# Quantised keys and values of a causal attention layer: keys rounded ahead of the values, key scale moved into the turning matmul

**Profile.** How to read it: one execution, slowest core, us unless ns; L and a number is a source line. 1 busy time by engine, 2 the same in 40 slices (tenths; PEclk the granted TensorE clock), 3 DMA queues, 4 the chain that set the end, 5 groups by cost and what they waited for, 6 DMA issues and landing times.

```text
span 472.9 us, 8651 instructions
## 1 busy us (share of the span) xinstructions
PE 388.4 (82%) x3394; PEld 323.4 (68%) x3394; DVE 332.8 (70%) x758; ACT 204.0 (43%) x364; POOL 188.3 (40%) x184
## 2 busy tenths in 40 slices
PE   1888788889869799972736889989899999999993
PEld 1666566779737687851515777679688778878882
DVE  6479897998747574678897866773767888844435
ACT  3246566547443333341090533341643554644430
POOL 2023344144425566523076055557107534740122
PEclk9998998999978999996756989999899999999998
DMA  8401120101423324000000000012000000000001
GB/s 329 165 24 60 27 63 24 42 2 40 184 81 144 111 95 96 1 0 1 0 0 1 0 1 2 0 60 98 0 2 3 0 1 1 0 2 0 1 2 44
DMA packets 6376, 20.23 MB, mean 43 GB/s; under 512 B 953, under 2 KB 1209, under 8 KB 6081
## 3 DMA queue, kind: packets, MB, share of 16 engines
q1 hardware_dynamic: 6336, 19.70, 12.2%
HBM read 19.13 MB, written 0.56 MB: 42 GB/s over the span
## 4 chain that ended last, share of the span: by engine, by line
PE 49%; DVE 29%; POOL 10%; issue 6%; ACT 5%; DMA 1%; DVEq 0%; POOLq 0%; ACTq 0%
PE ps L1239 9%; PE ps L187 6%; PE ps L188 5%; PE ps L181 4%; PE ps L183 3%; PE ps L819 3%; PE ps L182 3%; PE ps L959 3%; PE ps L929 3%; POOL stg L322 2%; DVE den L1365 2%; PE ps L1014 2%; PE ps L845 2%; DVE mx L1357 2%; DVE prob L1359 2%
## 5 line engine op out<-in xcount | busy, mean ns | idle before, releaser
L1239 PEld LDWEIGHTS ps<-q1s,hid 128*128 128x128 f32 (+1 forms) x512 | 63.8, 190 | 9.0 <-issue 4.5
L1239 PE MATMUL ps<-q1s,hid 128*128 128x128 f32 (+1 forms) x512 | 66.5, 277 | 1.3 <-DVE hid L1769 1.3
L1782 DVE SCALAR_TENSOR_TENSOR hid<-ps,msc,act 128x512 f32<-128x512 f32 x56 | 41.8, 748 | 31.9 <-PE ps L1239 26.0
L761 ACT ACTIVATE act<-ps,msc 128x512 f32<-128x512 f32 x56 | 38.2, 687 | 54.6 <-PE ps L188 52.9
L187 PE MATMUL ps<-xh,w13T 128*128 128x512 f32 x112 | 49.9, 445 | 2.7 <-DVE hid L1782 0.9
L445 POOL TENSOR_TENSOR room<-room,hid 128x512 f32<-128x512 f32 x16 | 20.9, 1305 | 68.0 <-DVE hid L1769 67.7
L188 PE MATMUL ps<-xl,w13T 128*128 128x512 f32 x112 | 44.9, 401 | 0.0
L316 POOL TENSOR_TENSOR prob<-prob,rden 128x512 f32<-128x512 f32 x24 | 24.7, 1046 | 44.5 <-DVE rden L1367 44.5
L371 POOL TENSOR_TENSOR hid<-hid,room 128x512 f32<-128x512 f32 x22 | 29.3, 1335 | 28.6 <-DVE hid L1591 16.3
L1591 DVE TENSOR_TENSOR hid<-act,ps 128x512 f32<-128x512 f32 x22 | 15.1, 684 | 24.9 <-ACT act L634 24.9
L420 POOL TENSOR_TENSOR qbd<-q1s,q2s 128x512 f32<-128x512 f32 x16 | 20.4, 1278 | 28.1 <-DVE q2s L1684 27.4
(11 more groups left out here) (254 smaller groups left out, 1035.3 us busy)
## 6 DMA issues: line engine op xcount, KB each, us to landing
room<-gates_dram SPq DMA_DIRECT2D x10, 512.0 KB, 4.9
stg<-wm_dram SPq DMA_DIRECT2D x8, 448.0 KB, 5.0
wst<-w_dram SPq DMA_DIRECT2D x8, 257.0 KB, 4.7
st<-wm_dram SPq DMA_DIRECT2D x4, 448.0 KB, 4.9
st<-wl_dram SPq DMA_DIRECT2D x1, 1280.0 KB, 9.0
room<-gu_dram SPq DMA_DIRECT2D x1, 1152.0 KB, 6.5
cT<-ctx_dram SPq DMA_DIRECT2D x2, 512.0 KB, 5.6
room<-d_dram SPq DMA_DIRECT2D x1, 704.0 KB, 7.7
```

The costliest lines, as they stand in the source:

```text
L761: nc.scalar.activation(act[:, c, :], bank(c), ACT.Silu, scale=msc[:, g:g + 1]).then_inc(s["m_act"], 1)
L1239: ins = T.matmul(ps[:, 6 + c, P * t:P * t + P], hid[r, c, P * t:P * t + P], w2T[r, m, :], start=(m == lo and t == 0), stop=(m == hi), skip ...
L1782: V.scalar_tensor_tensor(hid[:, c, :], bank(2 + c), msc[:, g:g + 1], act[:, c, :], ALU.mult, ALU.mult).then_inc(s["m_up"], 1)
```

**Old kernel.**

- time, median of 3: 474.58 us (471.75 to 476.33)
- profiled execution: 474.69 us, span 472.9 us
- busy over the span: TensorE 82%, VectorE 70%, ScalarE 43%, GpSimd 40%
- chain that ended last: TensorE 49%, VectorE 29%, GpSimd 10%, issue 6%, ScalarE 5%

**Reference program.**

```python
def qgroup(w):                       # groups of 128
    wmax, wmin = max(w2), min(w2)    # per group
    scales = clip(wmax - wmin, 1e-5) / 15
    base = clip(round(-wmin / scales), 0, 15)
    return (clip(round(w2 / scales) + base, 0, 15) - base) * scales

xn = rms(hidden_states, g1)
q, k, v = heads(xn @ qgroup(w_q).T), heads(xn @ qgroup(w_k).T), heads(xn @ qgroup(w_v).T)
k = qgroup(k)
q = q * cos + rot_half(q) * sin
k = k * cos + rot_half(k) * sin
v = qgroup(v)                        # k, v are shared by four query heads each
scores = where(causal, q @ k.T / sqrt(128), -1e30)
o = softmax(scores) @ v
h = hidden_states + o @ qgroup(w_o).T
```

**Modification.** The projection is split into two passes of 256 columns: the keys of all tiles first (banks 0 to 3), then the values (banks 4 to 7), starting when the first half of the tokens is ready. ScalarE copies the raw values to SBUF, so banks 4 to 7 are free for the first rotations. Ranges and scales of the keys are made alone, those of the values later, for one value head at a time: ranges from SBUF and scales in pairs 0 and 2, rounding on ScalarE and clipping on VectorE behind the rotations of those pairs, scaling on ScalarE at the start of pairs 1 and 3. The keys are no longer multiplied by their scale on GpSimd: VectorE makes (rounded - magic) x cosine and x sine in one operation each, and the turning matmul takes a diagonal matrix of the scales (made by GpSimd) in the identity's place. Key head 0 is made between the rotations of pair 0; key head 1 is made in pair 1, behind its second sum, and turned at the end of TensorE's list for that pair, behind the last rotation and `values1` of pair 0. In the list of VectorE the two halves of the softmax (`softmax_half(n, c, ...)`, the body of the loop of the former `softmax_in`) now stand apart, with a rotation between them; TensorE makes that rotation ahead of its second half of the scores.

```diff
@@ -149,6 +149,7 @@
         gates_d = nc.dram_tensor("gates_dram", (E, TOK), F32, kind="Internal").ap()
         ident = cst[:, C_ID:C_ID + P]
+        k_scale = v_sb.rearrange("p t s d -> p (t s) d")
         w2r = v_sb.rearrange("p t s d -> p (t s) d")[:, 0:2 * MT, :].rearrange("p (u g) d -> p u g d", g=MT)
         def home(n):
...
@@ -200,6 +201,10 @@
         def of_tiles(t, m):
             return t.rearrange("p a (i m c) -> p a i m c", m=2, c=P)[:, :, :, m, :]
+        def by_tile(t, b):
+            return t.rearrange("p (h t) d -> p t h d", h=2)[:, 2 * b:2 * b + 2, :, :]
         def of_batches(t, b):
@@ -397,16 +402,14 @@
             rstd(3)
             rstd(4, rs2)
-            for n in range(16):
-                dequant(st, qs, CLIP_ORDER[n], (s["q_clip"], 20 + n + 1), s["q_deq"])
-            for b in range(2):
-                pool.wait_ge(s["q_deq"], 12 + 8 * b + 8)
-                kk = st[:, 16 * b:16 * b + 16, :].rearrange("p (t g) d -> p t g d", g=4)[:, :, 0:2, :]
-                kc = k_cos[:, :, 512 * b:512 * b + 512].rearrange("p a (t d) -> p t a d", d=D)
-                cosK = cst[:, C_COSK:C_COSK + D].unsqueeze(1).unsqueeze(1).to_broadcast([P, 4, 2, D])
-                nc.gpsimd.tensor_tensor(kc, kk, cosK, ALU.mult).then_inc(s["k_cos"], 1)
+            def scale_diagonals(h):
+                for g in range(8 * h, 8 * h + 8):
+                    nc.gpsimd.tensor_scalar(k_scale[:, g, :], ident, qs["scale"][:, g:g + 1], None,
+                                            ALU.mult).then_inc(s["k_diag"], 1)
+            pool.wait_ge(s["q_stats"], 2)
+            scale_diagonals(0)
             def rotate_add(hp, i):
@@ -424,6 +427,7 @@
             for i in range(4):
                 rotate_add(0, i)
+            scale_diagonals(1)
             for hp in range(HP1):
                 for i in range(4):
                     if hp + 1 < HP1:
@@ -669,20 +673,39 @@
             turn_hi(3, vec[:, V_G1:V_G1 + 1])
-            for n in range(32):
-                g = ROUND_ORDER[n]
-                if n in (0, 12):
-                    sc.wait_ge(s["q_stats"], 2 + n // 12)
-                nc.scalar.activation(st[:, g, :], ps[:, g // 4, P * (g % 4):P * (g % 4) + P], ACT.Identity,
+            for b in range(4):
+                sc.wait_ge(s["kv_ps"], 4 + b + 1)
+                nc.scalar.activation(by_tile(st[:, 16:32, :], b), bank(4 + b).rearrange("p (t h d) -> p t h d", h=2, d=P),
+                                     ACT.Copy).then_inc(s["v_raw"], 1)
+            sc.wait_ge(s["q_stats"], 2)
+            for g in range(16):
+                o = 256 * (g % 2) + P * (g // 8)
+                nc.scalar.activation(st[:, g, :], ps[:, g % 8 // 2, o:o + P], ACT.Identity,
                                      scale=qs["recip"][:, g:g + 1], bias=magic[:]).then_inc(s["q_round"], 1)
             def keys_turned(h):
-                sc.wait_ge(s["k_turn"], 2 * h + 1)
-                nc.scalar.activation(kT[:, h, 0:512], bank(4 + 2 * h), ACT.Copy).then_inc(s["k_act"], 1)
+                for c in range(2):
+                    sc.wait_ge(s["k_turn"], 2 * h + c + 1)
+                    nc.scalar.activation(kT[:, h, 512 * c:512 * c + 512], bank(c), ACT.Copy).then_inc(s["k_act"], 1)
             keys_turned(0)
+            def values_whole(h):
+                sc.wait_ge(s["q_clip"], 20 + 16 * h + 16)
+                v = st[:, 16 + 8 * h:24 + 8 * h, :]
+                nc.scalar.activation(v, v, ACT.Copy, bias=-MAGIC).then_inc(s["v_whole"], 1)
+                sc.wait_ge(s["v_whole"], h + 1)
+                for g in range(16 + 8 * h, 24 + 8 * h):
+                    nc.scalar.activation(st[:, g, :], st[:, g, :], ACT.Copy,
+                                         scale=qs["scale"][:, g:g + 1]).then_inc(s["v_deq"], 1)
+            def values_round(h):
+                sc.wait_ge(s["q_stats"], 3 + h)
+                rounds(st, qs, 16 + 8 * h, 24 + 8 * h, s["q_round"])
             def attT_both(h):
                 for c in range(2):
@@ -704,21 +727,15 @@
             for hp in range(HP1):
                 if hp > 0:
                     attT_both(hp - 1)
+                if hp in (1, 3):
+                    values_whole(hp // 2)
                 exps(2 * HP0 + 2 + 2 * hp, float(P) ** -0.5)
-                if hp == 0:
-                    keys_turned(1)
-                    for t in range(NT):
-                        v = st[:, 4 * t + 2:4 * t + 4, :]
-                        sc.wait_ge(s["q_clip"], 20 + 16 + 2 * t + 2)
-                        nc.scalar.activation(v, v, ACT.Copy, bias=-MAGIC).then_inc(s["v_whole"], 1)
-                    for t in range(NT):
-                        for g in (4 * t + 2, 4 * t + 3):
-                            sc.wait_ge(s["v_whole"], t + 1)
-                            nc.scalar.activation(st[:, g, :], st[:, g, :], ACT.Copy,
-                                                 scale=qs["scale"][:, g:g + 1]).then_inc(s["v_deq"], 1)
+                if hp in (0, 2):
+                    values_round(hp // 2)
                 if hp > 0:
                     outputs(hp - 1)
+                if hp == 1:
+                    keys_turned(1)
             attT_copy(HP0 + HP1)
             for q in range(2):
@@ -1077,10 +1094,15 @@
             turn_norm(3)
-            pe.wait_ge(s["xl_ready"], 8)
-            for t in range(NT):
-                mm3(bank(t), xh[:, P * t:P * t + P], xl[:, P * t:P * t + P], wkv_h[:],
-                    wkv_l[:]).then_inc(s["kv_ps"], 1)
+            for first, w in ((0, 0), (4, 2 * P)):
+                for t in range(NT):
+                    if first == 0 and t % 4 == 0:
+                        pe.wait_ge(s["xl_ready"], 6 + t // 4 + 1)
+                    o = 256 * (t % 2)
+                    ins = mm3(ps[:, first + t // 2, o:o + 256], xh[:, P * t:P * t + P], xl[:, P * t:P * t + P],
+                              wkv_h[:, w:w + 2 * P], wkv_l[:, w:w + 2 * P])
+                    if t % 2:
+                        ins.then_inc(s["kv_ps"], 1)
             def rotate(hp, i):
@@ -1089,38 +1111,35 @@
                 b0 = rotation_bank(n)
                 x0, x1 = xh[:, 512 * c:512 * c + 512], xl[:, 512 * c:512 * c + 512]
-                last_use = n - (2 if n in (2, 4) else 1)
-                if n == 2 or n >= 4:
+                last_use = {2: 0, 3: 1}.get(n, n - 1)
+                if n < 2:
+                    pe.wait_ge(s["v_raw"], 2 * n + 2)
+                elif n != 4:
                     pe.wait_ge(s["r_q1"], last_use + 1)
                 mm2(bank(b0), wqT[:, 2 * hp + hh, :], x0, x1).then_inc(s["r_ps"], 1)
-                if n == 2 or n >= 4:
+                if n >= 2 and n != 4:
                     pe.wait_ge(s["r_q2"], last_use + 1)
                 mm2(bank(b0 + 1), wqR[:, 2 * hp + hh, :], x0, x1).then_inc(s["r_ps"], 1)
             pe.wait_ge(s["w_rot"], 1)
-            pe.wait_ge(s["q_round"], 20 + 12)
-            rotate(0, 0)
-            pe.wait_ge(s["q_round"], 20 + 24)
-            rotate(0, 1)
-            rotate(0, 2)
-            pe.wait_ge(s["q_round"], 20 + 32)
-            rotate(0, 3)
+            for i in range(4):
+                rotate(0, i)
             def turn_keys(h):
-                pe.wait_ge(s["k_sin"], 2)
-                pe.wait_ge(s["k_cos"], 2)
+                pe.wait_ge(s["k_diag"], 8 * h + 8)
                 for c in range(2):
-                    b = 4 + 2 * h + c
+                    pe.wait_ge(s["k_mul"], 2 * h + c + 1)
                     for t in range(4):
-                        o, k = P * t, 512 * c + P * t
-                        T.matmul(ps[:, b, o:o + P], k_cos[:, h, k:k + P], ident, start=True, stop=False,
+                        o, k, g = P * t, 512 * c + P * t, 8 * h + 4 * c + t
+                        T.matmul(ps[:, c, o:o + P], k_cos[:, h, k:k + P], k_scale[:, g, :], start=True, stop=False,
                                  skip_group_check=True)
-                        ins = T.matmul(ps[:, b, o:o + P], k_sin[:, h, k:k + P], ident, start=False, stop=True,
+                        ins = T.matmul(ps[:, c, o:o + P], k_sin[:, h, k:k + P], k_scale[:, g, :], start=False, stop=True,
                                        skip_group_check=True)
                     ins.then_inc(s["k_turn"], 1)
+            pe.wait_ge(s["q_round"], 20 + 16)
             turn_keys(0)
             def values1(hp, i):
@@ -1130,7 +1149,8 @@
                 b0 = output_bank(hp, q)
                 if i == 0:
                     pe.wait_ge(s["a_attT_act"], 2 * HP0 + 1 + 2 * hp + (1 if last else 2))
-                    pe.wait_ge(s["v_deq"], 16)
+                if hp % 2 == 0:
+                    pe.wait_ge(s["v_deq"], 4 * hp + 2 * i + 2)
                 if i == 2 and last:
                     pe.wait_ge(s["a_attT_dve"], 2)
                 elif i % 2 == 0 and (hp > 0 or q > 0) and (i == 0 or b0 == 6):
@@ -1139,7 +1159,7 @@
                 for t in range(2 * (i % 2), 2 * (i % 2) + 2):
```

(155 more changed lines are left out.)

**Forecast.** The stage was taken as a chain alternating between TensorE and VectorE: -14.5 + 12 + 3 + 1.5 = +2 us, and about 3 more for TensorE's lower clock, giving 479.5 us, 80% range 470 to 487.

**After the run.** Slower: a run takes 2.1% more time than it did.

The changed kernel took 482.96 us (median of 4, 482.73 to 486.08) against 473.41 us for the kernel before (4 executions, one more than above): a ratio of 1.0214, 95% interval 1.018 to 1.0248 (the medians alone give 1.0202), or about 9.5 us slower. Its profiled execution took 482.99 us.

A forecast was written before the change was run, and what follows sets the result against it.

The forecast's parts named there:

- What is won ahead of the first scores: Start of the stage to the scores of pair 0: range work, key scaling, one key head and a wait removed, 14.5 us earlier.
- Pair 0: Value ranges (about 2.5 us) and scales (about 2) ahead of the third rotation replace clips and second key head: no difference.
- Pair 1: Clips and products ahead of the third rotation, then values and key turns on TensorE: from 13.4 to about 25 us, +12.
- Pair 2: Third pair of the attention stage: ranges and scales cost about 3 us net.
- Pair 3: Last pair of the attention stage: scaling of values ahead of the exponential costs about 1.5 us.
- The lower clock: TensorE, idle for several us in pairs 0 and 1, restarts at the lower clock: about 3 us more.
- The way named for the other side: TensorE keeps its clock, values and turns overlap better, pair 1 loses only 6 us: about 470 us; faster by over 1%: 0.24.

**Why the prediction was right in direction and range, and where its sum was off.**

The main cause of the loss: the second key head and the second value head, which the kernel before made beside the work ahead of and in pair 0, now stand in the engines' lists of pairs 1 and 2 ahead of what the next scores wait for. The attention stage, from the normed tokens to the output projection, grew from 93.0 to 103.9 us, and order alone gave 9.8 us of it back. Without the second key head the changed kernel took 473.9 us (ratio 1.0009, 0.9981 to 1.0036), as long as the kernel before; with both of two order edits (that key head behind the rotations, copies of outputs ahead of the rounding) it took 476.0 us (1.0049, 1.0011 to 1.0087), and the stage 94.1 us.

- **What is won ahead of the first scores: forecast -14.5 us, measured -14.7** (39.64 to 24.95 us from the normed tokens to the first maximum). Narrower projection passes let VectorE take ranges of keys alone, and rounding starts 8.7 instead of 14.2 us after the normed tokens; VectorE's second two sine products, which took 5.6 us beside GpSimd's cosine products, have given way to two of 0.75 us together (for one key head). This part holds.
- **Pair 0: forecast no difference, measured +1.6 us** (17.66 to 19.28). TensorE makes a rotation ahead of its second half of the scores, so that half comes 2.9 instead of 1.95 us behind the first; and the scales took 3.1 us, not 2 (254.99 to 258.10), since two of their steps met GpSimd's work.
- **Pair 1: forecast +12 us, measured +13.7** (13.35 to 27.04). The steps were the forecast ones: six products and eight clips ahead of the third rotation (6.0 us), then on TensorE the fourth rotation, the values of pair 0 with the copy they wait for (4.4 us), eight turns (3.8 us), and VectorE idle for 10.2 us. Moving the key work behind the rotations cut the pair by 5.5 us, leaving it out cut it by 9.8. The rest, 3.9 us, is the block of values.
- **Pair 2: forecast +3 us, measured +10.3** (13.35 to 23.60). This is the term that was mis-sized, by 7.3 us, or by about 4.7 without the lower clock, which the forecast counted apart. The forecast summed VectorE's ranges and scales and did not follow ScalarE's list: there the rounding of the second value head waits for the scales, and the copies of pair 1's outputs, which free a bank for TensorE, stand behind it. TensorE waited 6.1 us for them. With the first copies ahead of the rounding the pair took 19.8 us; with ranges and scales moved to the idle time of pair 1 it took 14.8. So the order on ScalarE was worth 3.8 us by itself, and the scales' place, on which ScalarE's rounding hangs as well, 8.8 of the 10.3.
- **Pair 3: forecast +1.5 us for scaling values ahead of the exponential, measured 0.0.** TensorE's wait in pair 2 had given the clips time, and the scaling was over in time. Once that wait was removed by moving the scales, pair 3 up to the output projection rose from 9.03 to 11.15 us: 0.8 us by the scaling ahead of the softmax's first sum, 1.3 us behind it with TensorE at a granted clock of 0.65.
- **The lower clock: forecast about 3 us, measured about 4 by estimate.** It fell as forecast, to 0.73, 0.81 and 0.78 of 2.4 GHz in pairs 0 to 2, where the kernel before had 0.90, 1.00 and 1.00, after TensorE had stood idle for 3 to 7 us at a time. Its price lies within the terms of pairs 1 and 2: behind the wait of 6.1 us the fourth rotation, half of the values and the turns of the probabilities took 5.06 us at 0.51, and 3.06 us in the kernel before at 1.00. With the values ahead of them (1.23 against 0.65 us) that makes 2.6 us in pair 2; the fourth rotation (2.07 against 1.39) and the first half of the values (2.00 against 1.16 for the second) make 1.5 us in pair 1. It follows the waits and goes with them: with the value scales moved, pair 2 had 1.00. The mean of a pair says little of it: pair 2 took 23.7 us at 0.64 with the second key head left out and 23.6 at 0.78 with it.

In sum -14.7 + 1.6 + 13.7 + 10.3 + 0.0 = +10.9 us in the traces of the stage, against +5 forecast, so about twice the loss; the medians differ by 9.5 us, the start of the stage varying by some us between executions. The time of 482.96 us lies within the range of 470 to 487, which is 17 us wide. The way named for the other side, that pair 1 loses only 6 us because values and turns overlap with VectorE, did not happen; it takes another order in VectorE's list to come near it (8.2 us).

**What to carry to other kernels.**

Work moved off a long prologue costs nothing only where the receiving engine has idle time ahead of the point that the next step waits for; idle time behind that point (10.2 us of VectorE in pair 1 here) is where it should go. That is cheaper, not free: with the key work behind the rotations pair 1 was 5.5 us shorter and still 8.2 us longer than before. Follow every engine's list through the new stage, the engines with much idle time too: ScalarE, busy for 8.8 of the 23.6 us of pair 2, set its end by the order of two pieces. And when one wait is removed, price the next one behind it: of 8.8 us won in pair 2 by moving the value scales, 2.1 went in pair 3.

**What the runs showed of the hardware.**

Two tiny VectorE operations between SBUF tiles took several times their length while GpSimd worked. In pair 2 of the changed kernel the second step of the scales, 8 elements a partition, took 0.97 us and ended 0.03 us after GpSimd's division, which had begun 0.1 us before it:

```profile
301.54 1.04 POOL L321 TENSOR_TENSOR prob<-prob,rden 128x512 f32<-128x512 f32 x1
301.64 0.97 DVE L1695 TENSOR_SCALAR q_scale<-q_scale 128x8 f32<-128x8 f32 x1
```

With the scales moved to a time when GpSimd is idle, the same operation took 0.17 us:

```profile
288.54 0.17 DVE L1695 TENSOR_SCALAR q_scale<-q_scale 128x8 f32<-128x8 f32 x1
```

The step ahead of it, a subtraction of the same size, took 0.68 us beside GpSimd's addition of a rotation and 0.17 us without. The clips show it too: in the changed kernel's first key head four took 3.48 us from 232.98 us on, while GpSimd added two rotations for 2.49 us, and the next four 1.11 us. The Trainium skill, page "SBUF — State Buffer", section "SBUF: two separate sides", says that VectorE and GpSimd share one pair of SBUF ports as an exclusive lock, which whoever starts first holds for the whole instruction; on VectorE's side it names operations in a two-port mode or with two SBUF inputs. The trace agrees: the subtraction, which has two SBUF inputs, ended 0.02 us after GpSimd's addition (301.60 and 301.58 us), the 0.97 us step as said with GpSimd's division. Which mode that step and the clips ran in, with one SBUF tensor each, no run shows. ScalarE's rounding hung on that step in pair 2, so 0.8 us of it were on the path; what all such meetings cost together wasn't tried.
